# A two-image normalise, project and window-ratio kernel: edge halves, adding stores and wide logs put elsewhere in the order, and the last chunk worked in parts

## Chip, cores, metric

One Trainium2 chip, all 8 cores, each on its own two images of the batch of 16; nothing is exchanged. The metric is the device time of the slowest core in microseconds.

## What is computed

For x of shape (16, 56, 56, 384), in fp32, two layers, cut to what matters here:

```python
xn = group_norm(x)                       # 32 groups
x_h = shift_rows(xn) @ w_h + b_h         # each channel shifted by -2..2 rows
x_c = xn @ w_c + b_c
a = softmax(mlp(mean(2 * x_h + x_c)))    # gates, per image and channel
x = x + ((a0 + a1) * x_h + a2 * x_c) @ w_p + b_p

v = group_norm(x)
s = box_sum(v, width 5)
num = box_sum(s * s, channels 20)
d = box_sum(box_sum(v * v, width 5), channels 20)
x = x + nan_to_num(num / (d * norm), nan=1.0)
```

## The kernel before

Channels lie on partitions, in three tiles of 128 (KT = 3); an image is cut into 7 chunks of 8 rows (448 pixels). The first layer's weights are folded into one product per image, so a chunk costs three projections (`project:c.n`, 16 matmuls each) on TensorE, and ScalarE copies each out of PSUM into x1 and takes its square for the statistics (`keep:c.n`).

The second layer works on a chunk in these pieces. VectorE's scans make the sums over the width: `window` from x1, `energy` from the squares. ScalarE makes the squares (`square`) and squares the sums (`ssq`) once `fix` on VectorE has mended the cut ones. The sums over 20 channels are matmuls with a band matrix, fp32, or, for the numerator of most chunks of image 0, in two bfloat16 halves, of which `low` (VectorE) writes the lower. Channels near a border of two tiles need rows of the other tile: `edges` copies 19 to 38 partitions of both quantities (q = 0 the squared sums for the numerator, q = 1 the energy for the denominator) by DMA into an edge buffer, of which there are two in turn, and `edge` (VectorE, the edge half) writes its lower bfloat16 half. SyncE issues the copies in image 0; in image 1 it shares them with GpSimd. TensorE then does `tile:c.n` (one channel tile, denominator and numerator) or, in image 1, `dens:c` and `nums:c` (all three). ScalarE turns a denominator into its reciprocal by Ln and Exp, by tile (`tile`, 448 elements) or wide (`logs`, 1344). `quotient` or `ratio` on VectorE multiplies by the numerator into one of three ratio buffers, and GpSimd adds the buffer to the output in HBM with a DMA of 703.5 KB that accumulates (the adding store; x1 has been stored there before by SyncE). The last chunk adds x1 on VectorE and is stored by SyncE.

The order on each engine is written out by hand. A list of words is walked by all engines, and each picks what is its own, in that order; across engines only semaphores hold. `ROUND_BOTH` has the second image's projections beside the first image's windows (`@2` marks work of image 1, as 2), `ROUND_LAST` the rest. END is 6, A is 4, Z is 5. `done` counts chunks over both images, 0 to 13. An engine whose next instruction waits stands, with all behind it. So the place of `edge`, which waits for DMAs, in the words decides what of VectorE stands behind it, and the place of an adding store what stands behind it on GpSimd.

```python
        f"tile:{c}.0 tile:{c}.1 tile:{c}.2 window:{c + 2} square:{c + 2} quotient:{c}.0 quotient:{c}.1 quotient:{c}.2 "
        f"project:{c + 2}.0 keep:{c + 2}.0 fix:{c + 2} ssq:{c + 2} project:{c + 2}.1 energy:{c + 2} keep:{c + 2}.1 "
```

Waits that matter below: `window` of a chunk of image 0 waits until the tile two chunks earlier is done (it overwrites those sums); `tile:c` waits for `edge:c`; the Ln of a chunk waits until the adding store of three chunks earlier has landed (its ratio buffer); `copy_edges` waits for `ssq` and `energy` of its chunk.

Of the kernel before, what the change touches and what calls it, by code (L numbers as in the profile page):

```python
# [155 lines left out]
def build(nc, g, at, xP, whT, whsT, wcT, w_p, w_r1, w_r2, vecs, blob, ones, outP):  # L156
# [26 lines left out]
    END = CHUNKS - 1  # L183
    EDGES, EDGE_N = edge_rows(C)
# [7 lines left out]
    with ctx:  # L192
# [313 lines left out]
        s_ep = [sem(f"edges_copied_by_pool{b}") for b in range(2)]  # L506
        s_el = sem("edges_low_written")
# [8 lines left out]
        s_last = sem("last_out_stored")  # L516

        def wait(eng, s, value):
# [21 lines left out]
        ) + tuple(  # L540
            f"tile:{c}.0 tile:{c}.1 tile:{c}.2 window:{c + 2} square:{c + 2} quotient:{c}.0 quotient:{c}.1 quotient:{c}.2 "
            f"project:{c + 2}.0 keep:{c + 2}.0 fix:{c + 2} ssq:{c + 2} project:{c + 2}.1 energy:{c + 2} keep:{c + 2}.1 "
            f"edges:{c + 2} project:{c + 2}.2 keep:{c + 2}.2 "
            + f"low:{c + 2} " + (f"window:{END} square:{END} " if c == END - 3 else "")
            + f"window:{c + 2}@2 edge:{c + 2}" for c in range(END - 2)) + (
            f"project:{END}.0 keep:{END}.0 fix:{END} ssq:{END} project:{END}.1 energy:{END} keep:{END}.1 edges:{END} "
            f"project:{END}.2 keep:{END}.2",)

# [7 lines left out]
        ) + tuple(f"dens:{c} nums:{c} logs:{c} energy:{c + 2} edge:{c + 1} ssq:{c + 2} edges:{c + 2} ratio:{c} "  # L556
                  f"fix:{c + 3} square:{c + 3}" for c in range(CHUNKS))
        BY_CHUNK = ("low", "square", "window", "fix", "ssq", "energy", "edges", "edge", "tile", "quotient", "dens", "nums", "logs", "ratio")
# [404 lines left out]
        def _(dve):  # L963
# [36 lines left out]
            def do(it, i):  # L1000
# [267 lines left out]
                elif what == "ratio":  # L1268
# [4 lines left out]
                    for n in range(KT):  # L1273
                        if c == CHUNKS - 1:
                            dve.wait_ge(s_num, KT * done + n + 1)
                            dve.wait_ge(s_rec, GM + c + n + 1)
# [246 lines left out]
```

## Time and profile before

| what | us |
|---|---|
| three runs, median (lowest to highest) | 324.6 (323.76 to 325.21) |
| the profiled execution, its own time | 307.44 |
| its slowest core, span | 305.6 |
| the other cores, spans | 301.0 to 304.4 |
| VectorE busy in that span | 226.2 (74%) |
| TensorE busy | 257.7 (84%) |
| ScalarE busy | 198.5 (65%) |

The profile is of one execution, on the core that took longest. The span runs from the first to the last instruction; the profiled execution's own time is a little longer. The engines' shares are means over stages that differ: up to about 57 us loading and setup, to 134 the first image's projections, to 228 both images together, and from there the second image's windows alone.

### The profile page before, as it was taken

What the parts mean: (1) busy time and instruction counts of PE and PEld (TensorE: products, weight loads), DVE (VectorE), ACT (ScalarE), POOL (GpSimd) and SP (SyncE); (2) the same over time, 40 slices, a digit from 0 to 9 for tenths busy, and PEclk for the clock granted to TensorE, in tenths of its full rate; (3) what the DMA queues carried; (4) which work ended last, traced back from release to release, by engine and by line L of the source; (5) the groups of instructions that cost most, each with busy time, mean ns of one, the idle gap of its engine ahead of it and who ended that gap; (6) DMA issues with size and microseconds to landing.
All of it is one profiled execution on the core that took longest, in us unless ns stands there. A gap on an engine that the chain in (4) does not pass through costs nothing.

```text
span 305.6 us, 4051 instructions; the slowest of 8 cores (301.0 to 305.6 us)
## 1 busy us (share of the span) xinstructions
PE 257.7 (84%) x1260; PEld 135.3 (44%) x1260; DVE 226.2 (74%) x445; ACT 198.5 (65%) x386; POOL 78.2 (26%) x133
## 2 busy tenths in 40 slices
PE   0087999899999999999999997987958678899960
PEld 0065566455555556645545443543523323444420
DVE  2668459558755836567989798989978869999760
ACT  3534243575656667559887768686677978999540
POOL 5934700033120316301232210411020214232210
PEclk9999559999999997999999999999997999999995
DMA  7999920557988163491347567266700639778793
GB/s 220 279 314 279 179 74 6 180 133 189 230 240 254 53 212 95 167 290 46 97 138 155 131 128 196 17 141 136 195 9 11 79 59 174 131 123 125 123 149 114
DMA packets 25138, 44.85 MB, mean 147 GB/s; under 512 B 5850, under 2 KB 19640, under 8 KB 25117
## 3 DMA queue, kind: packets, MB, share of 16 engines
q1 hardware_dynamic: 20109, 33.53, 37.8%
q0 software_dynamic: 5008, 11.07, 23.8%
q8 instruction: 10, 0.16, 0.3%
q14 instruction: 11, 0.09, 0.1%
HBM read 13.46 MB, written 19.45 MB: 108 GB/s over the span
## 4 chain that ended last, share of the span: by engine, by line
PE 29%; DVE 27%; issue 16%; DMA 11%; SPq 9%; ACT 5%; POOL 1%; DVEq 0%; ACTq 0%; POOLq 0%
PE ps_md L1434 21%; DVE sums L1230 7%; DMA stg<-in_xP 5%; SPq L643 4%; DMA edge<-sums 4%; DVE sums L1207 3%; DMA sh<-hl 2%; DVE hl L1230 2%; SPq L591 2%; PE ps_p L1377 2%; SPq L649 2%; DVE w L1266 1%; PE ps_md L1338 1%; DVE xin L1278 1%; DVE edge L1259 1%
## 5 line engine op out<-in xcount | busy, mean ns | idle before, releaser
L1434 PE MATMUL ps_md<-hl,w 128*128 128x448 f16 (+1 forms) x378 | 80.0, 356 | 1.4 <-DVE w L1165 1.4
L1434 PE MATMUL ps_md<-sh,w 128*128 128x448 f16 (+3 forms) x294 | 63.5, 355 | 2.0 <-ACT x L887 2.0
L591 POOL DMA_DIRECT2D sh<-hl x84 | 40.4, 492 | 90.3 <-PE ps_md L1434 74.9
L1434 PEld LDWEIGHTS ps_md<-hl,w 128*128 128x128 f16 x378 | 37.0, 99 | 38.0 <-DVE w L1165 2.7
L1434 PEld LDWEIGHTS ps_md<-sh,w 128*128 128x128 f16 (+1 forms) x294 | 28.5, 98 | 28.9 <-ACT x L887 2.6
L887 ACT ACTIVATE x<-ps_md,yb 128x448 f32<-128x448 f32 x42 | 26.4, 628 | 21.8 <-PE ps_md L1434 16.1
L1327 PE MATMUL ps_md<-sums,cst 128*128 128x448 f32 x60 | 27.6, 564 | 5.1 <-ACT stg L928 3.1
L1010 DVE BATCH_NORM_STATS2 st<-xin 128x6 f32<-128x448 f32 x27 | 15.1, 614 | 15.3 <-DMA xin<-in_xP 15.3
L1230 DVE TENSOR_TENSOR_SCAN sums<-xq 128x464 f32<-128x464 f32 x24 | 25.2, 1105 | 0.4 <-ACT xq L902 0.4
L892 ACT ACTIVATE squared<-x 128x448 bf16<-128x448 f32 x42 | 24.2, 577 | 1.3
L902 ACT ACTIVATE xq<-x,nb,rs 128x448 f32<-128x448 f32 x30 | 20.5, 747 | 0.0
L1207 DVE TENSOR_TENSOR_SCAN sums<-x 128x464 f32<-128x464 f32 x18 | 18.9, 1106 | 0.1
L914 ACT ACTIVATE sums<-sums,nb,rs 128x464 f32<-128x464 f32 x18 | 12.6, 762 | 8.5 <-DVE sums L1217 8.5
L1302 PE MATMUL ps_nums<-x 128*128 128x96 f32 x18 | 4.2, 427 | 16.5 <-DMA x<-in_w_r 16.5
L1259 DVE TENSOR_TENSOR edge<-edge 64x928 bf16<-64x928 f32 x10 | 12.0, 1196 | 7.3 <-DMA edge<-sums 7.2
L1327 PEld LDWEIGHTS ps_md<-sums,cst 128*128 128x128 f32 x60 | 11.2, 194 | 11.9 <-ACT stg L928 4.0
L1327 PE MATMUL ps_nums<-hl,cst 128*128 128x448 f32 x24 | 10.3, 552 | 4.2 <-DVE stg L1266 1.9
L868 ACT CAST hl<-xin 128x1344 f16<-128x1344 f32 x6 | 7.9, 1309 | 8.5 <-DMA xin<-in_xP 8.5
L1402 PE MATMUL ps_nums<-arena,xin 128*128 128x384 f16 (+1 forms) x72 | 12.6, 327 | 0.0
L1207 DVE TENSOR_TENSOR_SCAN arena<-x 128x464 f32<-128x464 f32 x12 | 12.5, 1103 | 0.0
L1327 PE MATMUL ps_nums<-sums,cst 128*128 128x448 f32 x24 | 10.2, 548 | 1.9 <-DVE stg L1278 1.2
L1327 PE MATMUL ps_md<-hl,cst 128*128 128x448 f32 x24 | 10.2, 546 | 1.4 <-ACT stg L928 1.3
(203 smaller groups left out, 448.6 us busy)
## 6 DMA issues: line engine op xcount, KB each, us to landing
out_xP<-x SPq DMA_DIRECT2D x13, 703.5 KB, 5.1
xin<-in_xP SPq DMA_DIRECT2D x9, 672.0 KB, 6.6
sh<-hl SPq DMA_DIRECT2D x84, 56.0 KB, 2.5
out_xP<-w POOLq DMA_DIRECT2D x5, 703.5 KB, 7.4
out_xP<-xin POOLq DMA_DIRECT2D x4, 703.5 KB, 7.3
out_xP<-stg POOLq DMA_DIRECT2D x4, 703.5 KB, 7.1
sums<-in_xP SPq DMA_DIRECT2D x4, 672.0 KB, 12.9
hl<-stg SPq DMA_DIRECT2D x3, 672.0 KB, 7.4
```

The source lines that it names most:

```text
L591: eng.dma_start(sh[row:row + EACH, SLOT[c], parts, 2:2 + CPX], hl[place:P:SHIFT_PERIOD, tiles, src_parts, a:a + CPX]).then_inc(ready[SLOT[ ...
L887: nc.scalar.activation(x1_rows(n, c), pixels(ps_m[m % 2][:, a:a + CPX]), ACT.Identity, bias=yb[:, n:n + 1], scale=1.0 / WS, accum_out=st1[ ...
L892: nc.scalar.activation(pixels(squared[:, :]), x1_rows(n, c), ACT.Square, accum_out=st1[:, n, 1, c:c + 1]).then_inc(s_st1, 1)
L902: nc.scalar.activation(rows_of(squares(done)[:, kt, :], LEAD), x1_rows(kt, c), ACT.Square, bias=nb1[:, kt:kt + 1], scale=rs1[:, kt:kt + 1] ...
L914: ins = nc.scalar.activation(buffer(done)[0][:, 0, kt, :], window_sums(done)[:, kt, :], ACT.Square, bias=nb5[:, kt:kt + 1], scale=rs1[:, k ...
L1010: ins = nc.vector.bn_stats(st0[:, kt, d, :], src[:, kt, :])
L1207: nc.vector.tensor_tensor_scan(window_sums(done)[:, kt, :], x1[:, c, kt, LEAD:ROW], x1[:, c, kt, 0:SLAB], 0.0, ALU.add, ALU.subtract).then ...
L1230: nc.vector.tensor_tensor_scan(buffer(done)[0][:, 1, kt, :], squares(done)[:, kt, LEAD:ROW], squares(done)[:, kt, 0:SLAB], 0.0, ALU.add, A ...
L1259: nc.vector.tensor_tensor(high(down), up, high(up), ALU.subtract).then_inc(s_el, 1)
L1327: nc.tensor.matmul(bank(done, n, q), k("band32"), windows(S[:, q, n, :]), start=True, stop=False)
L1402: last = nc.tensor.matmul(fold_ps[c % len(fold_ps)][0:rows_n, 0:C], left[:, t, lp, kt * P:kt * P + rows_n], wp16[:, t, rp, :], start=(e == ...
L1434: last = nc.tensor.matmul(ps_m[m % 2][:, 0:CPX + e], w16[0:k_rows, i, f, wpart, n * P:(n + 1) * P], rhs, start=(t == 0), stop=(t == len(te ...
```

## The change

It alters the order of words and a few conditions.

1. In `ROUND_BOTH` the edge half of chunk c+1 stands behind the quotients of chunk c (before, that of chunk c+2 closed the round); `fix` stands right behind `window`, `ssq` behind the second `keep` instead of the first. Around the last chunk of image 0 the same is done.
2. Chunks 5 and 6 of image 0 are done by `dens`, `nums`, `logs` and `ratio` (one wide Ln and Exp) instead of three tiles. The numerator of chunk 6 stays fp32.
3. The adding stores have a word of their own, `add`, which stands behind the chunk's projections in `ROUND_BOTH`, and behind the next `edges` in `ROUND_LAST`.
4. The last chunk (done 13): its energy edges are copied as soon as the energy is there, its squared sums' edges after `ssq`, with an edge half each (`edge_q`, `edge`); its first two denominators are begun one chunk earlier (`ahead`), in banks that are free; its numerator's bands are done in bfloat16 halves, for which VectorE writes one more `low`.

```diff
+        def den_bank(done, n):
+            if done == LAST:
+                return (ps_m[0], ps_p, ps_m[1])[n][:, 0:CPX]
+            return (ps_dens[:, n, :] if done >= WIDE else ps_den[(KT * done + n) % 2])[:, 0:CPX]
...
-            f"tile:{c}.0 tile:{c}.1 tile:{c}.2 window:{c + 2} square:{c + 2} quotient:{c}.0 quotient:{c}.1 quotient:{c}.2 "
-            f"project:{c + 2}.0 keep:{c + 2}.0 fix:{c + 2} ssq:{c + 2} project:{c + 2}.1 energy:{c + 2} keep:{c + 2}.1 "
-            f"edges:{c + 2} project:{c + 2}.2 keep:{c + 2}.2 "
-            + f"low:{c + 2} " + (f"window:{END} square:{END} " if c == END - 3 else "")
-            + f"window:{c + 2}@2 edge:{c + 2}" for c in range(END - 2)) + (
+            f"tile:{c}.0 tile:{c}.1 tile:{c}.2 window:{c + 2} fix:{c + 2} square:{c + 2} quotient:{c}.0 quotient:{c}.1 "
+            f"quotient:{c}.2 edge:{c + 1} project:{c + 2}.0 keep:{c + 2}.0 project:{c + 2}.1 keep:{c + 2}.1 ssq:{c + 2} energy:{c + 2} "
+            f"edges:{c + 2} project:{c + 2}.2 keep:{c + 2}.2 add:{c} low:{c + 2} "
+            + (f"window:{c + 2}@2" if c < END - 3 else f"window:{END} fix:{END} square:{END}")
+            for c in range(END - 2)) + (
...
-            f"tile:{A}.2@1 ssq:0 energy:0 edge:{END}@1 quotient:{A}.2@1 edges:0 tile:{Z}.0@1 square:1 fix:1 "
-            f"tile:{Z}.1@1 quotient:{Z}.0@1 window:{END} quotient:{Z}.1@1 tile:{Z}.2@1 edge:0 quotient:{Z}.2@1 ssq:1 "
-            f"energy:1 edges:1 tile:{END}.0@1 quotient:{END}.0@1 tile:{END}.1@1 quotient:{END}.1@1 tile:{END}.2@1 "
-            f"quotient:{END}.2@1 fix:2 square:2",
+            f"tile:{A}.2@1 ssq:0 energy:0 edges:0 quotient:{A}.2@1 edge:{END}@1 add:{A}@1 dens:{Z}@1 nums:{Z}@1 square:1 "
+            f"logs:{Z}@1 fix:1 window:{END} ratio:{Z}@1 edge:0 ssq:1 energy:1 edges:1 add:{Z}@1 dens:{END}@1 nums:{END}@1 "
+            f"logs:{END}@1 ratio:{END}@1 add:{END}@1 fix:2 square:2",
...
+                  + f"nums:{c} logs:{c} energy:{c + 2} " + (f"low:{END} edge_q:{END} " if c == END - 1 else "")
+                  + f"edge:{c + 1} ssq:{c + 2} edges:{c + 2} ratio:{c} add:{c} "
...
             wait(eng, s_el, done - 1)
+            eng.wait_ge(s_tap, done + 1)
+            if done == LAST:
+                for kt, first, count, row in rows:
+                    eng.dma_start(buffer(done)[1][row:row + count, 1, :],
+                                  buffer(done)[0][first:first + count, 1, kt, :]).then_inc(last_copied, 16)
             eng.wait_ge(s_sq, done + 1)
...
-                if done < CHUNKS - 1 and q == 0:
+                if (done < CHUNKS - 1 or done == LAST) and q == 0:
...
+                elif what == "ahead":
+                    pe.wait_ge(s_tap, LAST + 1)
+                    for n in range(KT - 1):
+                        own_channels(LAST, n, 1)
```

The order on VectorE in one round of the two-image stage, before (from the second window sum of a round to the next low half; L1207 is a window sum, L1266 the quotients, L1217 the fix, L1230 and L1238 the energy, L1249 the low half, L1259 the edge half):

```order
L1207 SCALAR_TENSOR_TENSOR arena<-x 128x464 x3
L1259 TENSOR_TENSOR edge<-edge 64x928
L1207 SCALAR_TENSOR_TENSOR sums<-x 128x464 x3
L1266 SCALAR_TENSOR_TENSOR xin<-ps_nums,xin 128x8x56 x3
L1217 TENSOR_TENSOR sums<-sums,cut 128x24x2 x2
L1230 SCALAR_TENSOR_TENSOR sums<-xq 128x464 x3
```

And after the change, at the same place (L1224, L1290, L1234, L1247 and L1283 are the window sum, quotients, fix, energy and edge half):

```order
L1224 SCALAR_TENSOR_TENSOR arena<-x 128x464 x3
L1224 SCALAR_TENSOR_TENSOR sums<-x 128x464 x3
L1234 TENSOR_TENSOR sums<-sums,cut 128x24x2 x2
L1290 SCALAR_TENSOR_TENSOR xin<-ps_nums,xin 128x8x56 x3
L1283 TENSOR_TENSOR edge<-edge 64x928
L1247 SCALAR_TENSOR_TENSOR sums<-xq 128x464 x3
```

The edge half went from between the window sums to behind the next quotients, and the fix ahead of them.

GpSimd's DMAs between the images, before, from the adding store of chunk 4 to that of chunk 0 of image 1 (L753 and L762 are adding stores, L643 edge copies, of chunks 0, 1 and 2 of image 1):

```order
L753 DMA out_xP<-xin 128x1407
L643 DMA sh<-hl 10x2x464
L643 DMA sh<-hl 9x2x464
L753 DMA out_xP<-stg 128x1407
L643 DMA edge<-sums 10x2x464
L643 DMA edge<-sums 9x2x464
L753 DMA out_xP<-w 128x1407
L643 DMA edge<-sums 10x2x464
L643 DMA edge<-sums 9x2x464
L762 DMA out_xP<-xin 128x1407
```

And after the change (L779 adding stores, L666 edge copies):

```order
L666 DMA sh<-hl 10x2x464
L666 DMA sh<-hl 9x2x464
L779 DMA out_xP<-xin 128x1407
L666 DMA edge<-sums 10x2x464
L666 DMA edge<-sums 9x2x464
L779 DMA out_xP<-stg 128x1407
L779 DMA out_xP<-w 128x1407
L666 DMA edge<-sums 10x2x464
L666 DMA edge<-sums 9x2x464
L779 DMA out_xP<-xin 128x1407
```

Each store went behind the copies that followed it, and those of chunks 5 and 6 now follow each other.

TensorE's end, after the change, from the denominators of chunk 12 to the first numerator of chunk 13 (L1351 is a band in fp32, L1346 and L1347 its bfloat16 halves, L1356 an edge band); before, both chunks' denominators and numerators followed each other whole, all bands fp32:

```order
L1351 MATMUL ps_md<-sums,cst 128x448 x3
L1356 MATMUL ps_md<-edge,one 128x448 x3
L1351 MATMUL ps_md<-sums,cst 128x448
L1351 MATMUL ps_p<-sums,cst 128x448
L1351 MATMUL ps_nums<-sums,cst 128x448 x3
L1356 MATMUL ps_md<-edge,one 128x448
L1356 MATMUL ps_p<-edge,one 128x448
L1356 MATMUL ps_nums<-edge,one 128x448 x3
L1351 MATMUL ps_md<-sums,cst 128x448
L1356 MATMUL ps_md<-edge,one 128x448
L1346 MATMUL ps_nums<-sums,one 128x448
L1347 MATMUL ps_nums<-w,one 128x448
```

Two bands and two edge bands of the last chunk's denominators now stand ahead of, and among, the numerators of the chunk before.

## Rows read from the trace of the kernel before

**Rows 1.** The page's first line
```profile
span 305.6 us, 4051 instructions; the slowest of 8 cores (301.0 to 305.6 us)
```

**Rows 2.** Busy us by stage: PE, PEld, DVE, ACT, POOL; clock, DMA share, GB/s
```profile
188.00:204.00 16.00, 14.89 (x73) 7.28 (x71) 14.14 (x18) 12.16 (x27) 4.58 (x8) 1.00 0.53 112
```

**Rows 3.** Waits of 137 to 225 us: total, times, longest
```profile
ACT sums L914 <- DVE sums L1217: 8.5, 4, 2.3
...
DVE edge L1259 <- DMA edge<-sums: 5.2, 4, 2.2
```

**Rows 4.** VectorE's timeline, one round: start, us, instruction, idle before
```profile
174.95 3.16 DVE L1207 TENSOR_TENSOR_SCAN sums<-x 128x464 f32<-128x464 f32 x3
178.02 1.66 DVE L1266 SCALAR_TENSOR_TENSOR xin<-ps_nums,xin 128x448 f32<-128x448 f32 x3
179.60 0.32 DVE L1217 TENSOR_TENSOR sums<-sums,cut 128x48 f32<-128x48 f32 x2
179.83 3.15 DVE L1230 TENSOR_TENSOR_SCAN sums<-xq 128x464 f32<-128x464 f32 x3
...
183.26 1.60 DVE L1249 TENSOR_TENSOR w<-sums 128x1392 bf16<-128x1392 f32 x1
...
188.88 1.20 DVE L1259 TENSOR_TENSOR edge<-edge 64x928 bf16<-64x928 f32 x1 [0.96 <-DMA edge<-sums]
```

**Rows 5.** ScalarE's timeline, single pieces
```profile
184.59 0.61 ACT L928 ACTIVATE stg<-ps_md,tinyc 128x448 f32<-128x448 f32 x1
...
187.99 2.06 ACT L902 ACTIVATE xq<-x,nb,rs 128x448 f32<-128x448 f32 x3
...
213.90 0.62 ACT L887 ACTIVATE x<-ps_md,yb 128x448 f32<-128x448 f32 x1
...
259.79 1.38 ACT L948 ACTIVATE stg<-ps_md,tinyc 128x1344 f32<-128x1344 f32 x1 [0.29 <-PE ps_md L1332]
...
262.43 2.09 ACT L914 ACTIVATE hl<-arena,nb,rs 128x464 f32<-128x464 f32 x3
```

**Rows 6.** VectorE's timeline, between the images and two rounds after
```profile
227.98 0.20 DVE L1171 TENSOR_REDUCE mp<-st 128x6 f32<-128x42 f32 x1 [1.37 <-ACT squared L892]
...
246.70 1.19 DVE L1259 TENSOR_TENSOR sh<-sh 64x928 bf16<-64x928 f32 x1 [3.74 <-DMA sh<-hl]
...
253.48 0.32 DVE L1217 TENSOR_TENSOR arena<-arena,cut 128x48 f32<-128x48 f32 x2
...
260.08 0.32 DVE L1217 TENSOR_TENSOR arena<-arena,cut 128x48 f32<-128x48 f32 x2
```

**Rows 7.** GpSimd's timeline, an adding store and the edge copies behind it
```profile
238.89 0.86 POOL L753 DMA_DIRECT2D out_xP<-xin  x1 [14.13 <-DVE xin L1266]
239.66 1.29 POOL L643 DMA_DIRECT2D sh<-hl  x2
```

**Rows 8.** DMA: landing times of the stores into the output; the software queue's row
```profile
DMA to landing us min/median/max: 4.6/7.2/8.6
...
q0 software_dynamic: 1009, 3.78, 78.9%
```

**Rows 9.** TensorE's timeline: projections of a chunk, then a tile, then projections
```profile
157.30 1.49 PE L1434 MATMUL ps_md<-sh,w 128*128 128x448 f16 x7
...
166.40 0.91 PE L1327 MATMUL ps_md<-sums,cst 128*128 128x448 f32 x2
...
171.10 1.49 PE L1434 MATMUL ps_md<-sh,w 128*128 128x448 f16 x7
...
181.17 0.37 PE L1322 MATMUL ps_nums<-sums,one 128*128 128x448 bf16 x1
```

**Rows 10.** TensorE's timeline, the last chunk's first numerator
```profile
292.58 0.92 PE L1327 MATMUL ps_nums<-sums,cst 128*128 128x448 f32 x2
```

**Rows 11.** VectorE's timeline, the last two chunks' quotients
```profile
289.90 1.69 DVE L1278 SCALAR_TENSOR_TENSOR w<-ps_nums,w 128x448 f32<-128x448 f32 x3
293.91 0.63 DVE L1278 SCALAR_TENSOR_TENSOR xin<-ps_nums,xin 128x448 f32<-128x448 f32 x1 [2.31 <-PE ps_nums L1332]
```

More of the change, by code:

```diff
@@ L551, in build @@
             f"moments1 tile:{A}.0@1 quotient:{A}.0@1 tile:{A}.1@1 gather norm1 fix:0 square:0 quotient:{A}.1@1 "
-            f"tile:{A}.2@1 ssq:0 energy:0 edge:{END}@1 quotient:{A}.2@1 edges:0 tile:{Z}.0@1 square:1 fix:1 "
-            f"tile:{Z}.1@1 quotient:{Z}.0@1 window:{END} quotient:{Z}.1@1 tile:{Z}.2@1 edge:0 quotient:{Z}.2@1 ssq:1 "
-            f"energy:1 edges:1 tile:{END}.0@1 quotient:{END}.0@1 tile:{END}.1@1 quotient:{END}.1@1 tile:{END}.2@1 "
-            f"quotient:{END}.2@1 fix:2 square:2",
-        ) + tuple(f"dens:{c} nums:{c} logs:{c} energy:{c + 2} edge:{c + 1} ssq:{c + 2} edges:{c + 2} ratio:{c} "
+            f"tile:{A}.2@1 ssq:0 energy:0 edges:0 quotient:{A}.2@1 edge:{END}@1 add:{A}@1 dens:{Z}@1 nums:{Z}@1 square:1 "
+            f"logs:{Z}@1 fix:1 window:{END} ratio:{Z}@1 edge:0 ssq:1 energy:1 edges:1 add:{Z}@1 dens:{END}@1 nums:{END}@1 "
+            f"logs:{END}@1 ratio:{END}@1 add:{END}@1 fix:2 square:2",
+        ) + tuple(f"dens:{c} " + (f"ahead:{END} " if c == END - 1 else "")
+                  + f"nums:{c} logs:{c} energy:{c + 2} " + (f"low:{END} edge_q:{END} " if c == END - 1 else "")
+                  + f"edge:{c + 1} ssq:{c + 2} edges:{c + 2} ratio:{c} add:{c} "
                   f"fix:{c + 3} square:{c + 3}" for c in range(CHUNKS))
-        BY_CHUNK = ("low", "square", "window", "fix", "ssq", "energy", "edges", "edge", "tile", "quotient", "dens", "nums", "logs", "ratio")
+        BY_CHUNK = ("edge_q", "add", "ahead", "low", "square", "window", "fix", "ssq", "energy", "edges", "edge", "tile", "quotient", "dens", "nums", "logs", "ratio")
         def items(words, i):
@@ L629, in shifts, with copy_edges @@
                     shift(eng, i, d, moves, ready)
-        def copy_edges(eng, i, c, rows, copied):
+        def copy_edges(eng, i, c, rows, copied, last_copied):
             done = CHUNKS * (i - 1) + c
@@ L694, in do @@
                 elif what == "edges":
-                    copy_edges(sp, i, c, EDGES if i < B else EDGES[0::2], s_e)
-                elif what == "ratio" and c == CHUNKS - 1:
+                    copy_edges(sp, i, c, EDGES if i < B else EDGES[0::2], s_e, s_le)
+                elif what == "ratio" and CHUNKS * (i - 1) + c == LAST:
                     for kt in range(KT):
@@ L747, in do @@
                         clear_pads(r, s_rz)
-                elif what == "quotient" and n == KT - 1:
+                elif what == "edges" and i == B:
+                    copy_edges(pool, i, c, EDGES[1::2], s_ep, s_lep)
+                elif what == "add" and CHUNKS * (i - 1) + c < LAST:
                     done = CHUNKS * (i - 1) + c
@@ L752, in do @@
                     pool.wait_ge(s_st[c], 16 * i)
-                    pool.dma_start(out_v[i - 1, c], ratio(done), accum_op=ALU.add).then_inc(s_acc[done % len(ratios)], 16)
-                elif what == "edges" and i == B:
-                    copy_edges(pool, i, c, EDGES[1::2], s_ep)
-                elif what == "ratio" and c < CHUNKS - 1:
-                    done = CHUNKS * (i - 1) + c
-                    pool.wait_ge(s_st[c], 16 * i)
-                    pool.wait_ge(s_rat, GM + KT * (c + 1))
                     pool.dma_start(out_v[i - 1, c], ratio(done), accum_op=ALU.add).then_inc(s_acc[done % len(ratios)], 16)
@@ L1479, in do @@
                             own_channels(done, n, 0)
+                        if done == LAST - 1:
+                            pe.wait_ge(s_lel, 1)
+                            for n in range(KT - 1):
+                                near_channels(LAST, n, 1)
                         for n in range(KT):
```

84 lines of the change are left out of this document (53 added, 31 removed), and 2 rows, old and new, of the table ROUND_BOTH.

## The prediction

> **What bounds the kernel now.** I read the whole first: the slowest core spans 305.6 us [rows 1], and the profiled execution took 307.44 us; the sum below is made against that. The three shown runs have a median of 324.6 us, 17.2 us (5.6%) above it, and nothing in the trace says where those go; at the end I scale by 324.6/307.44 = 1.056. Then the stage where both images are in work: in the 16 us from 188 to 204, TensorE is busy 14.89 and VectorE 14.14 [rows 2]. The busy shares don't decide, so I went to the waits. VectorE stands four times, 5.2 us, before the edge halves (L1259) because the edge rows are still being copied, and ScalarE stands 8.5 us before the squares of the sums (L914) for VectorE's fix (L1217) [rows 3]. VectorE's own list of one round shows why this is the bound: from 174.95 until the edge half at 188.88 it has one gap, the 0.96 before that half [rows 4]. Without the gap a round is about 14.2 us of work: 188.88 - 0.96 - 174.95 = 12.97, and 1.24 for the half. TensorE needs less: three projections 9.1 us (157.30 to 166.40), a tile 4.7 (166.40 to 171.10), 13.8 together [rows 9]. ScalarE's parts are 3.4 for three Ln/Exp pairs (184.59 to 187.99), 2.0 for squares, three keeps at about 1.3 and 2.0 for the squared sums [rows 5]: 11.3.
>
> Between the images VectorE waits 3.74 us at the edge half at 246.70 [rows 6]. The copies for it were issued by GpSimd at 239.66, right behind an adding store issued at 238.89 [rows 7]; such a store takes 7.2 us in the middle to land [rows 8], so until 246.1, and VectorE is released 0.6 later. After that, rounds repeat every 6.6 us (253.48 to 260.08) [rows 6].
>
> **The two-image stage: -5.8 us.** The half of chunk c+1 now stands behind the quotients of chunk c, a round after its copies were issued, so its gap goes. The first window sum of the stage still has to wait for the first tile's numerators, because it overwrites their input: TensorE is through with that tile at about 157.5 (its next projection starts at 157.30 [rows 9]). From there four rounds of 14.2 put the last one at 200.1. Its parts without a last window sum are 11.1 (211.2); then window 3.07, fix 0.24, energy 3.4, window 3.07, edge half 1.24 (times from [rows 4]) give 222.2 for the moments of the second image. They stood at 227.98 [rows 6], behind a further 1.37 on ScalarE's statistics. That last wait goes too: with the fix moved up, ScalarE no longer stands for it, and the statistics follow TensorE's last projection, at 157.5 + 4 x 13.8 + 9.1 less a little, by about 1.5 plus one 2.0 of squares: before 222.
>
> Covers that this needs: TensorE may start tile c+1 only after its edge half, now 3.07 + 0.24 + 1.6 + 1.24 = 6.1 us into VectorE's round. A tile starts at least 4.7 before the round, so the half is done 10.9 after it and wanted at 13.8: 2.9 us of cover. The adding stores, moved behind the projections' shift copies on GpSimd, are issued 3 to 7 us later; the ring of three ratio buffers wants them two rounds (28 us) later, so I cost that at nothing. If that cover were gone, ScalarE's Ln would wait.
>
> **Between the images: -3.5 us.** Copies of chunk 0's edges now go ahead of the adding store on GpSimd, which removes the 3.74 [rows 6]. Wide logs for chunks 5 and 6 replace six pairs of 1.13 (6.8 us, [rows 5]) by two of 2.64 (259.79 to 262.43, [rows 5]), 1.5 us less on ScalarE, and let all numerators and denominators of a chunk be done in one go. The new order has a wait of its own: from the end of the norm ScalarE must do squares 2.0, the last pair 1.1, squared sums 2.0, squares 2.0 and the wide pair 2.6 = 9.7; VectorE in that time has 0.24 + 0.55 + 3.4 + 0.6 + 1.24 + 0.24 + 3.07 = 9.3. I take 0.4 for it. The norm's own start gains about 0.2. From the moments to the fix of chunk 2 were 253.48 - 227.98 = 25.5; now 22.0. Bounds: -1.5 (a TensorE slower after standing idle delays the wide logs) to -4.
>
> **Two adding stores together: +1.7 us.** They are put last in each word list, so those of chunks 5 and 6 come out one behind the other, both after the copies of chunk 1's edges and before those of chunk 2's. By the sums so far, chunk 1's energy ends at 222.2 + 20.3 = 242.5, the stores are issued at about 243.7 and 244.7, and the first lands 7.2 later [rows 8], at 250.9. What the second adds: the software queue had 78.9% of 31 us for 3.78 MB [rows 8], so 24.5 us, and a store of 703.5 KB (0.72 MB) has 4.7 of it: 255.6. Copies issued behind it land 0.5 later, as at 246.70: 256.1. VectorE comes to that half at 244.2 + 0.24 + 3.4 + 1.24 + 1.65 + 0.24 + 3.4 = 254.4. Stall 1.7. From then one store a round (6.6 us) against 4.7 of queue time drains it. Bounds: 0 (the two overlap) to 4.2 (the second takes a full 7.2).
>
> **The end: -0.2 us.** The last numerator's bands in bfloat16 halves: now 0.92 for two fp32 passes [rows 10], then two at about 0.2 each from start to start (0.37 with its pipeline end, [rows 9]), so 0.35 less ahead of each result. But the first result alone lies on the path: behind it stand three quotient-and-add pairs of 1.2 us on VectorE, and the numerators wait for the quotients of chunk 5 (289.90 to 291.5, [rows 11]). These come about 1.2 later, because TensorE does two of the last energy bands (0.75 each) and their edge passes first, of which only 0.6 was idle before. VectorE's low half (1.5 us, as at 183.26 [rows 4]) and the small energy half (0.6) fit where it stood for the last edge copies. First ratio: before at 293.91 [rows 11], then 0.2 earlier. Bounds: +1.0 (two more issues of about 0.8 on SyncE before the last copies) to -0.8.
>
> **Sum.** -5.8 - 3.5 + 1.7 - 0.2 = -7.8, so 299.6 for the profiled time; times 1.056 that is -8.2 on 324.6: **316.4 us**.
>
> **Rivals.** *The two stores don't hold up the copies.* If both land within 8.6 us, the longest landing here [rows 8], of the second's issue, that is 253.3, before VectorE asks. Then -9.5, 314.6 us. For it: stores pipeline. Against: copies issued 0.8 behind one landed just after it [rows 7]. On the price of a store the Trainium skill (DMA: Bandwidth & Descriptors, Anatomy of one DMA) has 2.0 us plus the bytes at 436 GB/s, which makes an estimate of 3.7 us for 703.5 KB; the row has 7.2, and by 3.7 the stall would be nothing and the result this rival's.
>
> *The wait moves to the low half.* ScalarE now squares the sums after the second keep: in a round that begins with a tile at P, the second projection is done at P + 10.8, keep P + 12.1, squares P + 14.1, and VectorE asks at P + 4.8 + 9.5 = P + 14.3. Only 0.2 of slack. If it is a microsecond late in each of four rounds, 4 us come back: -3.8, 320.6 us. For it: the slack. Against: VectorE's 14.2 is the longer period, so the slack grows by 0.4 a round.
>
> *Slower: the software queue never drains.* Place: edge halves of the second image from chunk 2. With s us of queue per store, the first stall is 2s - 10.4 and, for s over 6.6, each of the four following rounds loses s - 6.6. At s = 8.6 [rows 8] that is 6.8 + 8 = 14.8 against 9.5 gained: +5.3, 330 us. It decides from s = 7.7. Against: 4.7 by the queue's row.
>
> *Nothing comes of it.* The shown runs are 5.6% longer than the profiled one; if TensorE is what is longer there, its 13.8 becomes 14.6 and bounds the round. Even then its waits go, so this gives about half, 320; no change at all needs that and the late low half together.
>
> **Chances.** Forecast 0.50; stores overlap 0.17; low half late 0.18; slower queue 0.05; no change 0.10. A change of 0.5% (1.6 us) is about what a measurement can tell. Faster 0.86 (the first three, and a little for mixed cases), same 0.08, slower 0.06. The range reaches from the overlap rival with the larger bounds of the ends (313.5) to the late low half with a little more (321.8).
>
> **What would show it.** Right: no VectorE wait for copies in the two-image stage, moments near 222, the half at 246.70 without its 3.7, the fix of chunk 2 near 244, one wait of 1 to 3 us at the half two rounds later, rounds of 6.6 around it. Wrong: waits of VectorE on ScalarE's squared sums, TensorE waiting for edge halves, or more than one wait behind the adding stores. If the moments stand later than 225, the first step has failed and with it most of the forecast.

## The result, and the profile after

The changed kernel is slightly slower: 1.0085 times the time of the kernel before, with a 95% interval of [1.0049, 1.0121]. The medians of 22 runs each were 330.16 us after and 325.28 us before; the forecast was 316.4, 2.5% under the 324.6 of before. The medians, like that 324.6, hold executions that a disturbance lengthens by 6 to 7% in either kernel, and the ratio leaves these out: the factor 1.056 of the prediction measured nothing of the kernel.

The first line of the page after stands against [rows 1]:

```profile
span 308.3 us, 4045 instructions; the slowest of 8 cores (302.6 to 308.3 us)
```

This is 2.7 us more where the sum had -7.8. VectorE's two longest waits that end between 137 and 225 us (total, times, longest) are now these:

```profile
DVE arena L1266 <- ACT sums L931: 1.3, 1, 1.3
DVE sums L1224 <- PE ps_nums L1356: 0.9, 1, 0.9
```

No wait for edge rows is in the list; the four of [rows 3] are gone, as forecast. The rounds take 14.4 us each, where 14.2 was forecast (173.35, 187.72, 202.09 on VectorE's timeline, where [rows 4] has the same instruction):

```profile
173.35 3.13 DVE L1224 TENSOR_TENSOR_SCAN sums<-x 128x464 f32<-128x464 f32 x3
...
187.72 3.13 DVE L1224 TENSOR_TENSOR_SCAN sums<-x 128x464 f32<-128x464 f32 x3
...
202.09 3.13 DVE L1224 TENSOR_TENSOR_SCAN sums<-x 128x464 f32<-128x464 f32 x3
```

But then VectorE's timeline of 220 to 270 us, against [rows 6]:

```profile
223.44 1.19 DVE L1283 TENSOR_TENSOR edge<-edge 64x928 bf16<-64x928 f32 x1
229.32 0.20 DVE L1188 TENSOR_REDUCE mp<-st 128x6 f32<-128x42 f32 x1 [4.70 <-ACT squared L909]
...
246.67 1.20 DVE L1283 TENSOR_TENSOR sh<-sh 64x928 bf16<-64x928 f32 x1
...
252.92 0.32 DVE L1234 TENSOR_TENSOR arena<-arena,cut 128x48 f32<-128x48 f32 x2
...
267.17 1.19 DVE L1283 TENSOR_TENSOR edge<-edge 64x928 bf16<-64x928 f32 x1 [3.89 <-DMA edge<-sums]
```

VectorE had done its work of the stage at 224.6 and waited 4.70 for the statistics; the moments come at 229.32, not near 222. The prediction had called moments later than 225 the sign that its first step failed. The half that waited 3.74 has no wait, but one two rounds and more later waits 3.89. To see what the statistics waited for, follow the chain back: ScalarE's keep stood 7.75 us for TensorE, and TensorE's projections of chunk 6 (L1458) show why:

```profile
207.57 1.87 PE L1458 MATMUL ps_md<-hl,w 128*128 128x448 f16 x9
215.69 2.77 PE L1458 MATMUL ps_md<-sh,w 128*128 128x448 f16 x7 [6.25 <-issue]
218.26 3.22 PE L1458 MATMUL ps_md<-hl,w 128*128 128x448 f16 x9
221.31 1.49 PE L1458 MATMUL ps_md<-sh,w 128*128 128x448 f16 x7
```

TensorE stood 6.25 us ahead of the first matmul that reads shift rows. "issue" names no releaser, so I looked at who writes those rows. SyncE's queue in that stretch:

```profile
197.66 3.30 SPq L666 DMA_DIRECT2D edge<-sums  x4
201.06 8.81 SPq L609 DMA_DIRECT2D sh<-hl  x10
```

and GpSimd's:

```profile
196.23 2.94 POOL L609 DMA_DIRECT2D sh<-hl  x6 [13.45 <-PE ps_md L1458]
199.16 0.94 POOL L779 DMA_DIRECT2D out_xP<-stg  x1
```

The store at 199.16 (chunk 2's) is one of the four that the change moved; the row of the store itself says that it landed 7.9 us later, at 207.1. SyncE began its ten copies at 201.06, inside that time, and took 8.81 us to issue them. Their own row (one copy's issue in ns, min/median/max; then us to landing) against the same ten before:

```profile
L609 SPq DMA_DIRECT2D sh<-hl x10: 592/596/2430, 201.1 to 209.0; - x10
...
DMA to landing us min/median/max: 2.0/2.8/6.6
```

```profile
L591 SPq DMA_DIRECT2D sh<-hl x10: 577/579/620, 202.0 to 207.6; - x10
...
DMA to landing us min/median/max: 2.0/2.3/2.5
```

(The second fence is the kernel before.) Read copy by copy, this is two things. Here are the first copy, the next six and the last three:

```profile
L609 SPq DMA_DIRECT2D sh<-hl x1: 2430/2430/2430, 201.1 to 201.1; - x1
DMA to landing us min/median/max: 5.0/5.0/5.0
...
L609 SPq DMA_DIRECT2D sh<-hl x6: 593/596/927, 203.5 to 207.1; - x6
DMA to landing us min/median/max: 2.0/2.4/3.1
...
L609 SPq DMA_DIRECT2D sh<-hl x3: 592/597/908, 207.7 to 209.0; - x3
DMA to landing us min/median/max: 5.3/6.1/6.6
```

The first copy, issued 1.9 us behind the store of chunk 2, held SyncE for 2.43 us. The copies between were nearly as quick as before. The last three were issued behind the next adding store, that of chunk 3:

```profile
L779 POOL DMA_DIRECT2D out_xP<-w x1: 869/869/869, 207.5 to 207.5; - x1
...
DMA to landing us min/median/max: 7.7/7.7/7.7
```

The last copy was issued at 209.0 and landed 6.6 us later, at 215.6: TensorE went on at 215.69. Had it landed in 2.3 us, the median of before, this would have been at 211.3. TensorE was through with chunk 5 at 209.4, so by this estimate about 1.9 us of the 6.25 come from the late issue and 4.4 from the slow landing. In the kernel before, the ten copies were all issued by 208.2, and the next store only at 210.6. Core 1 of this same execution bears it out: its ten copies took 7.06 us to issue, the last was issued 0.1 us behind the next store and landed in 2.4, and TensorE waited 0.58 there. On the other seven cores it waited 4.9 to 6.3. The first two groups behind that wait ran long as well, 2.77 and 3.22 against 1.49 and 1.87, at a lower granted clock: 0.86 as a mean (the last number but two) in the row of busy times of 204 to 228 us. This makes 2.6 us on top of the 6.25.

```profile
204.00:228.00 24.00, 17.75 (x79) 8.45 (x78) 20.39 (x28) 12.36 (x30) 1.26 (x2) 0.86 0.50 127
```

On seven of the eight cores VectorE waits 2.4 to 4.7 us for the statistics.

The span's difference of 2.7 us divides as follows, taken between the same instructions in both traces. Up to the last fold (136.12 before, 137.60 after) +1.48, ahead of everything that the change touches; the same place lies anywhere from 134.15 to 139.97 in the traces below, so I take this as scatter. The stage up to the moments -0.14. The moments to the fix of chunk 2 (25.50 to 23.60) -1.90. From there to chunk 13's energy +3.88, the one stall behind the two adding stores. The last chunk (13.63 to 13.26) -0.37, and what follows the last add -0.25.

### The profile page after: what moved, and what is told of

Same layout as the page of the kernel before. It is cut to its first block, busy times and chain, and to the rows that moved or that the text cites. A ratio compares the mean times of both kernels' runs of the same rounds, so it can differ in the third digit from the quotient of the medians.

```text
span 308.3 us, 4045 instructions; the slowest of 8 cores (302.6 to 308.3 us)
## 1 busy us (share of the span) xinstructions
PE 257.6 (84%) x1260; PEld 135.2 (44%) x1260; DVE 229.4 (74%) x447; ACT 198.3 (64%) x378; POOL 79.7 (26%) x135
## 4 chain that ended last, share of the span: by engine, by line
PE 62%; DVE 12%; DMA 8%; ACT 6%; issue 5%; SPq 3%; POOL 0%; DVEq 0%; ACTq 0%
PE ps_md L1458 40%; PE ps_md L1351 6%; DMA one<-in_ones 5%; PE ps_nums L1426 3%; DVE sums L1247 3%; DMA edge<-sums 3%; SPq L672 2%; PE ps_md L1362 2%; PE ps_nums L1351 2%; PE ps_nums L1356 1%; PE ps_md L1356 1%; PE ps_p L1401 1%; DVE sh L1283 1%; PE ps_nums L1346 1%; DVE hl L1247 1%
## 5 line engine op out<-in xcount | busy, mean ns | idle before, releaser
L1458 PE MATMUL ps_md<-hl,w 128*128 128x448 f16 (+1 forms) x378 | 81.2, 361 | 0.6 <-DVE w L1182 0.6
L1458 PE MATMUL ps_md<-sh,w 128*128 128x448 f16 (+3 forms) x294 | 64.6, 360 | 6.3 <-issue 6.3
L1458 PEld LDWEIGHTS ps_md<-hl,w 128*128 128x128 f16 x378 | 37.6, 100 | 38.1 <-issue 3.8
L1458 PEld LDWEIGHTS ps_md<-sh,w 128*128 128x128 f16 (+1 forms) x294 | 28.7, 99 | 33.7 <-issue 8.0
L1351 PE MATMUL ps_md<-sums,cst 128*128 128x448 f32 x58 | 27.8, 586 | 5.1 <-ACT xin L945 3.9
L1247 DVE TENSOR_TENSOR_SCAN sums<-xq 128x464 f32<-128x464 f32 x24 | 25.2, 1108 | 0.6 <-ACT xq L919 0.4
L1224 DVE TENSOR_TENSOR_SCAN sums<-x 128x464 f32<-128x464 f32 x18 | 18.9, 1104 | 0.9 <-PE ps_nums L1356 0.9
L1351 PEld LDWEIGHTS ps_md<-sums,cst 128*128 128x128 f32 x58 | 11.5, 204 | 11.9 <-issue 8.2
L1426 PE MATMUL ps_nums<-arena,xin 128*128 128x384 f16 (+1 forms) x72 | 14.2, 356 | 0.9 <-DVE xin L1146 0.9
L1283 DVE TENSOR_TENSOR edge<-edge 64x928 bf16<-64x928 f32 (+1 forms) x10 | 11.4, 1141 | 4.1 <-DMA edge<-sums 3.9
L1224 DVE TENSOR_TENSOR_SCAN arena<-x 128x464 f32<-128x464 f32 x12 | 12.5, 1104 | 0.0
L1327 PEld LDWEIGHTS ps_nums<-x 128*128 128x128 f32 x18 | 3.9, 331 | 17.2 <-DMA x<-in_w_r 17.2
L1351 PE MATMUL ps_nums<-hl,cst 128*128 128x448 f32 x24 | 10.0, 551 | 1.7 <-DVE w L1303 1.0
L1356 PE MATMUL ps_md<-edge,one 102*128 102x448 bf16 x29 | 9.6, 377 | 1.8 <-DVE edge L1283 1.8
## 6 DMA issues: line engine op xcount, KB each, us to landing
out_xP<-x SPq DMA_DIRECT2D x13, 703.5 KB, 4.2
out_xP<-w POOLq DMA_DIRECT2D x5, 703.5 KB, 7.3
out_xP<-xin POOLq DMA_DIRECT2D x4, 703.5 KB, 7.3
out_xP<-stg POOLq DMA_DIRECT2D x4, 703.5 KB, 7.5
```

The source lines that it names most:

```text
L1224: nc.vector.tensor_tensor_scan(window_sums(done)[:, kt, :], x1[:, c, kt, LEAD:ROW], x1[:, c, kt, 0:SLAB], 0.0, ALU.add, ALU.subtract).then ...
L1247: nc.vector.tensor_tensor_scan(buffer(done)[0][:, 1, kt, :], squares(done)[:, kt, LEAD:ROW], squares(done)[:, kt, 0:SLAB], 0.0, ALU.add, A ...
L1283: nc.vector.tensor_tensor(high(down), up, high(up), ALU.subtract).then_inc(s_el, 1)
L1351: nc.tensor.matmul(bank(done, n, q), k("band32"), windows(S[:, q, n, :]), start=True, stop=False)
L1356: nc.tensor.matmul(bank(done, n, q), k16(f"edge{n}")[0:EDGE_K, :], windows(high(edges[0:EDGE_K, q, :])), start=False, stop=True).then_inc( ...
L1426: last = nc.tensor.matmul(fold_ps[c % len(fold_ps)][0:rows_n, 0:C], left[:, t, lp, kt * P:kt * P + rows_n], wp16[:, t, rp, :], start=(e == ...
```

## The experiments

In the table, "stage" is the time of the moments against 227.98, less the start's difference at the last fold; "between" is from the moments to the fix of chunk 2 (25.50 before); "pair" is VectorE's wait behind the two adding stores. All from the profiled execution of each kernel. For the run with the stores early there is no ratio; its span of 305.4 us stands against 308.3 after and 305.6 before. The ratios hold for the whole program, the other columns for its slowest core.

| kernel | ratio to before | stage | between | pair |
|---|---|---|---|---|
| after | 1.0085 [1.0049, 1.0121] | -0.1 | 23.6 | 3.9 |
| stores early | not given | -4.8 | 22.2 | 6.4 |
| shift copies first | 1.0274 [1.0212, 1.0335] | +10.3 | 22.2 | 4.0 |
| pair split | 0.9893 [0.9854, 0.9931] | -0.8 | 23.6 | 0 |
| before, stores late | 1.0104 [1.0057, 1.0150] | +5.9 | 25.5 | no pair |
| early and split | 0.9783 [0.9754, 0.9812] | -4.8 | 22.1 | 0 |
| the same, TensorE kept busy | 0.9745 [0.9706, 0.9784] | -4.8 | 21.7 | 0 |
| the same, last chunk as before | 0.9770 [0.9739, 0.9801] | -4.8 | 22.4 | 0 |
| before, new order only | 0.9839 [0.9811, 0.9867] | -4.8 | 24.9 | no pair |
| one store early | 0.9961 [0.9934, 0.9988] | -4.8 | 22.3 | 5.9 |
| one store late | 1.0078 [1.0038, 1.0117] | -0.2 | 23.6 | 3.6 |
| plain stores (wrong result) | 0.9661 [0.9623, 0.9700] | -4.8 | 22.4 | 0 |

**The stores of the stage early.** One edit of the kernel after:

```diff
-            f"quotient:{c}.2 edge:{c + 1} project:{c + 2}.0 ...
-            f"... keep:{c + 2}.2 add:{c} low:{c + 2} "
+            f"quotient:{c}.2 add:{c} edge:{c + 1} project:{c + 2}.0 ...
+            f"... keep:{c + 2}.2 low:{c + 2} "
```

> The changed kernel with the adding stores of the two-image stage back behind the quotients, ahead of the projections' shift copies; all else as changed. Collision theory (the late adding store shares the DMA engines with the shift copies of chunk 6, so these land late): the ten copies of chunk 6 are issued in about 6.3 us instead of 8.8 and land by about 210, TensorE's 6.25 us wait ahead of the last projections shrinks to under 1.5 and the 2.6 us of low clock behind it go too; moments of the second image 6 to 8 us earlier, the time 6 to 8 us shorter than the changed kernel's, so about 2% faster than before. Queue-order theory (the shift copies are late only because they stand on SyncE behind the edge copies of chunk 4): the wait stays at 4 to 6 us and the time as the changed kernel's.

The wait ahead of chunk 6 was gone and the moments stood at 222.59 without a wait. SyncE issued the ten copies at the old pace, and the copies of the edges behind the pair of stores came later still:

```profile
199.01 6.23 SPq L609 DMA_DIRECT2D sh<-hl  x10
```

```profile
222.59 0.20 DVE L1188 TENSOR_REDUCE mp<-st 128x6 f32<-128x42 f32 x1
...
261.59 1.18 DVE L1283 TENSOR_TENSOR edge<-edge 64x928 bf16<-64x928 f32 x1 [6.43 <-DMA edge<-sums]
```

The first store of the pair landed after 10.2 us, the second after 15.2. The place of the loss was right, but the time was not: 6 to 8 us less than the kernel after were expected, and the span fell by 2.9, of which 2.1 lie ahead of the last fold. The stage and what follows it to the fix of chunk 2 won 6.1 us. This wait took back 2.5 of them (it had been 3.9), one of 1.0 on TensorE behind it another 1.0, and the last chunk and the final stores 1.7.

**Shift copies first on SyncE.** The rival was that only the order on the queue is wrong, with the edge copies ahead:

```diff
-            f"edges:{c + 2} project:{c + 2}.2 keep:{c + 2}.2 add:{c} low:{c + 2} "
+            f"project:{c + 2}.2 edges:{c + 2} keep:{c + 2}.2 add:{c} low:{c + 2} "
```

> The changed kernel with SyncE's edge copies issued behind the shift copies of the same chunk instead of ahead of them; adding stores late as changed. Queue-order theory: the shift copies of chunk 6 start at about 195.6 instead of 201 and land by 204 to 205, no TensorE wait, 6 to 8 us gained; the edge half of chunk 4 may wait up to 2 us. Collision theory: the copies start ahead of the adding store and share the DMA engines only with its first part, so most of the wait goes as well, but the later part of the copies is still slowed where the store of chunk 2 is in flight: issue of ten takes over 7 us and a rest of wait of 0 to 2 us stays.

It was the slowest of all. The ten copies still took 8.44 us to issue, and what stands behind them is now late: VectorE waits 19.2 us in all at three edge halves, two of them in the stage (15.2 us) and the third, of 4.0, behind the pair of stores as in the kernel after. TensorE no longer waits for shift rows ahead of chunk 6.

```profile
200.84 8.44 SPq L609 DMA_DIRECT2D sh<-hl  x10
209.38 3.29 SPq L666 DMA_DIRECT2D edge<-sums  x4
```

```profile
DVE edge L1283 <- DMA edge<-sums: 19.2, 3, 7.8
```

So this order is no repair; the stage needs its edge copies ahead. Nor is the other order the cause by itself: the kernel before and the one with the stores early have it, and TensorE does not wait for shift rows there.

**The pair of stores split.**

```diff
-            f"... ssq:1 energy:1 edges:1 add:{Z}@1 dens:{END}@1 nums:{END}@1 "
+            f"... ssq:1 energy:1 add:{Z}@1 edges:1 dens:{END}@1 nums:{END}@1 "
```

> The changed kernel with the adding store of chunk 5 issued ahead of the edge copies of chunk 1 of image 1, so that the stores of chunks 5 and 6 no longer follow each other. If the software queue serves in order: the 3.9 us wait of VectorE at the edge half two rounds later falls under 0.5, and the time is 3 to 4 us shorter than the changed kernel's; TensorE's wait ahead of the last projections stays. If that wait came from the edge copies themselves (SyncE's part), it stays at 3 to 4 us and the time too.

The two stores, now one round apart, landed in 7.3 and 7.6 us, and no edge half waits there; the stage's own loss stayed (4.07 at the moments). The ratio fell by 1.9%, about 5.9 us, where 3 to 4 were expected; the wait of the profiled core had been 3.9, and on the other cores of the kernel after it was 3.2 to 5.7.

**The kernel before with its stores late.** The stores of the two-image stage get the place that the change gave them, and nothing else changes:

```diff
-                elif what == "quotient" and n == KT - 1:
+                elif what == "add":
...
-            + f"low:{c + 2} " + (f"window:{END} square:{END} " if c == END - 3 else "")
+            + f"add:{c} low:{c + 2} " + (f"window:{END} square:{END} " if c == END - 3 else "")
```

> The kernel before with only one thing changed: its adding stores of the two-image stage stand behind the projections' shift copies. Collision theory: the shift copies of chunk 6 take 8 to 9 us to issue and land 5 to 6 us behind their last issue, TensorE waits for them 2 to 4 us ahead of chunk 6 and runs the first projection behind at the low clock (2.6 us), so the kernel is 3 to 6 us slower than before. Queue-order theory: within 1 us of before. Neutral theory of the forecast (late stores cost nothing): within 1 us of before.

Late stores cost 1.0% in the old order too, but not as expected, by another victim: VectorE's waits for edge copies there grow from 5.2 us [rows 3] to 11.1, the longest from 2.2 to 4.3, while the shift copies suffer little (6.75 us to issue) and TensorE has no wait for them. Their last copy landed in 2.3 us: the next adding store was issued only at 215.1, 5.4 us behind it.

**Both repairs together.** The first and the third edit:

> The kernel after with both edits that helped or showed something: the adding store of each chunk of the two-image stage back behind its quotient, and the second adding store of the pair moved ahead of the last edge operation of the round before. Theory (each stall has a cause of its own, and the pair's stall took back what the early stores gave): the moments come near 222 to 223 us, no wait of more than 1 us at the edge half behind the pair, stores land in 7 to 8 us each. Time: 3.6 us less than the run with the early stores alone (its 6.4 us wait shrinks to under 3), or about 5 us below the split alone; 0.965 to 0.985 of the kernel before. Rival (the store moved ahead finds the software queue still full, because everything before it comes 6 us earlier): its wait only moves one edge half back, and the time is that of the split alone, 0.989.

The page and VectorE's timeline of this kernel:

```profile
span 298.9 us, 4045 instructions; the slowest of 8 cores (295.5 to 298.9 us)
```

```profile
224.27 0.20 DVE L1188 TENSOR_REDUCE mp<-st 128x6 f32<-128x42 f32 x1
...
246.39 0.32 DVE L1234 TENSOR_TENSOR arena<-arena,cut 128x48 f32<-128x48 f32 x2
...
253.00 0.32 DVE L1234 TENSOR_TENSOR arena<-arena,cut 128x48 f32<-128x48 f32 x2
```

Stage -4.8 (forecast -5.8), from moments to fix 22.1 (forecast 22.0), stall 0, last chunk 13.26 against 13.63, -0.4 (forecast -0.2). From the fix of chunk 2 to chunk 13's energy it takes 29.85 us, exactly as before. The time is 2.2% below the kernel before. No edge half waits from there on, so the rival, that the wait only moves one edge half back, is out.

**TensorE kept busy.** To this kernel, 8 matmuls whose results nobody reads ahead of the gather of the second image's moments, and 10 ahead of the density passes that follow:

```diff
+                    if i == B:
+                        pe.wait_ge(s_me, GM * B)
+                        keep_busy(8, one16)
                     pe.wait_ge(s_m1, i)
...
                         pe.wait_ge(s_me, GM * B)
+                        keep_busy(10, one16)
```

> As the run with early and split stores, and 8 matmuls whose results nobody reads ahead of the mask gather of the last chunk's moments, and 10 ahead of the six fp32 density passes behind the moments, so that TensorE is not idle there. Theory (the idle time ahead of them is why these six passes took 4.1 to 4.8 us instead of 2.4): they take 2.4 us, and the stretch from the moments to the fix of chunk 2 gets 1 to 2 us shorter; 0 to 2 us less in all. Rival (the clock is lowered by something else, or the extra matmuls delay the real ones): no gain, or 0.5 to 1 us more.

The six passes without them and with them:

```profile
230.86 3.99 PE L1351 MATMUL ps_md<-sums,cst 128*128 128x448 f32 x6 [2.20 <-ACT xin L945]
```

```profile
230.76 2.52 PE L1351 MATMUL ps_md<-sums,cst 128*128 128x448 f32 x6 [1.75 <-ACT xin L945]
```

and the granted clock (the last number but two) from 228 to 253 us, in the same order:

```profile
228.00:253.00 25.00, 21.97 (x65) 9.73 (x63) 23.95 (x41) 23.14 (x30) 6.35 (x9) 0.88 0.64 97
```

```profile
228.00:253.00 25.00, 21.22 (x70) 9.61 (x69) 24.36 (x43) 23.43 (x30) 6.41 (x10) 1.00 0.68 98
```

So the idle time ahead was the reason for the low clock. On the path only 0.4 us is left of it (VectorE's ratio of chunk 5 waits 0.31 instead of 0.72), less than the 1 to 2 expected, and the two ratios' intervals overlap: the clock is shown, a gain in time is not. Of the versions with a right result this one has the lowest ratio.

**The last chunk as before.** Part 4 of the change undone in the kernel with both repairs (no `ahead`, `low`, `edge_q`, one group of copies, fp32 bands):

```diff
-            if done == LAST:
-                return (ps_m[0], ps_p, ps_m[1])[n][:, 0:CPX]
...
-        ) + tuple(f"dens:{c} " + (f"ahead:{END} " if c == END - 1 else "")
...
+        ) + tuple(f"dens:{c} " + ""
```

> As the run with early and split stores, but the last chunk as in the kernel before: no copies of the energy edges apart, one edge operation, num bands in fp32 in one piece. Forecast of the end was -0.2 us, and the profile of the changed kernel showed -0.35 us from the tap of chunk 13 to the last add: so undoing it costs 0.2 to 0.5 us, too little for the timing to tell from nothing. Rival (TensorE's num bands in halves save a full wait of VectorE at the end): 1 us or more.

0.9770 against 0.9783: nothing that a timing can tell. The trace has 13.49 us for the last chunk instead of 13.26. VectorE's wait ahead of the first result is longer with fp32 bands (2.2 instead of 0.9), but the one ahead of chunk 12's ratio is shorter by about as much (0.3 instead of 1.6).

**The new order alone.** The kernel before with only its word list of the two-image stage changed, the stores where they were:

```diff
-            + f"window:{c + 2}@2 edge:{c + 2}" for c in range(END - 2)) + (
+            f"quotient:{c}.2 edge:{c + 1} project:{c + 2}.0 keep:{c + 2}.0 project:{c + 2}.1 keep:{c + 2}.1 ssq:{c + 2} energy:{c + 2} "
...
```

> The kernel before with only the order of the two-image stage changed: edge halves a round later, fixes and sums of squares with them; the adding stores where they were, the chunk logs and the last chunk as before. Theory (the order is worth what the first step said, once the stores stay early): moments near 222 us instead of 227.98, the 3.7 us wait at the edge half behind them still there, and 5 to 6 us less: 0.981 of the kernel before, 0.975 to 0.990. Rival (the gain is taken back behind the moments, by the pair of adding stores or the same wait grown longer): 0.99 to 1.0.

The moments came at 222.46, and the wait between the images stayed:

```profile
240.62 1.19 DVE L1259 TENSOR_TENSOR sh<-sh 64x928 bf16<-64x928 f32 x1 [3.68 <-DMA sh<-hl]
```

This part alone is worth 1.6%. Wide logs, stores behind the copies and the last chunk add 0.6% (0.9783 against 0.9839), once the pair is split; the two intervals just touch, so this is at the edge of what the timing can tell.

**One store.** Of the four late stores of the stage only one, that of chunk 2, has changed sides with chunk 6's six shift copies on GpSimd. Two kernels, from the kernel after: this one early and three late; and this one late and three early.

```diff
+            f"quotient:{c}.2 " + (f"add:{c} " if c == END - 4 else "") + f"edge:{c + 1} project:{c + 2}.0 ...
+            f"... keep:{c + 2}.2 " + ("" if c == END - 4 else f"add:{c} ") + f"low:{c + 2} "
```

> The kernel after with one adding store of the two-image stage back behind its quotient: that of chunk 2, the only one that the change moved behind chunk 6's shift copies on GpSimd. The other three stay late, the pair is as in the kernel after. Theory (this one transfer, in flight while SyncE issues its ten shift copies, is the stage's whole loss): SyncE's ten issues take 6.2 us again instead of 8.8, TensorE does not wait 6.3 us ahead of chunk 6, moments at 222.6 to 224.3 us instead of 229.32, and time and pair stall as in the run with all stores early: span 304 to 306, 0.990 to 1.003 of the kernel before. Rival (the late stores load the queues everywhere, as they did in the kernel before with its stores late): the wait shrinks by half at most, moments later than 226.

> The reverse: all adding stores of the two-image stage early but that of chunk 2. Theory: moments 228 to 230 us, the 6 us wait of TensorE ahead of chunk 6 and the slow issue of SyncE as in the kernel after, 1.003 to 1.012 of the kernel before. Rival (it takes several late stores): moments before 226.

With this one store early, SyncE needs 6.36 us for its ten copies, TensorE does not wait and the moments stand at 223.88. With only this one late, everything is back (its moments stand at 231.66, but its last fold is 3.85 us later than before, so the stage gives -0.2):

```profile
203.43 8.32 SPq L609 DMA_DIRECT2D sh<-hl  x10
```

```profile
218.08 2.77 PE L1458 MATMUL ps_md<-sh,w 128*128 128x448 f16 x7 [6.27 <-issue]
```

```profile
231.66 0.20 DVE L1188 TENSOR_REDUCE mp<-st 128x6 f32<-128x42 f32 x1 [4.67 <-ACT squared L909]
```

Moving this one transfer of 703.5 KB is enough for the whole loss of the stage. It acts together with the next one, of chunk 3, which this kernel issues at 209.85: SyncE's last two copies, issued at 210.5 and 211.1, landed after 6.9 us each, the six ahead of them after 2.0 to 2.5.

**Plain stores.** The kernel after, with all its stores where they are, but writing instead of adding. It leaves out x1 for those chunks, so its result is wrong and it serves to measure only:

```diff
-                    pool.dma_start(out_v[i - 1, c], ratio(done), accum_op=ALU.add)...
+                    pool.dma_start(out_v[i - 1, c], ratio(done))...
```

> The kernel after with its stores at the same places, writing the result plainly instead of adding it to what lies in memory (the residual of image 1 and 2 is left out for those chunks, so the work is less by the reading). Theory of the size (the adding is what makes a store take 7 to 8 us and two of them 12 to 15): a plain store of the same 703 KB lands in 4 to 5 us, SyncE's ten issues take 6.2 to 7.5 us, the wait ahead of chunk 6 shrinks below 2 us and that of the edge half behind the pair below 1 us: 5 to 9 us less than the kernel after, about 0.98 of the kernel before. Rival (it is the bytes of a store and their place in the queue, not the adding): landings of 6 to 7 us, waits within 1 us of the kernel after, and the same time as it.

```profile
L609 SPq DMA_DIRECT2D sh<-hl x10: 592/596/620, 201.2 to 207.0; - x10
...
DMA to landing us min/median/max: 2.0/2.3/2.5
```

```profile
L779 POOL DMA_DIRECT2D out_xP<-stg x4: 547/567/577, 198.8 to 280.2; - x4
...
DMA to landing us min/median/max: 3.6/4.7/6.8
```

At the same place in the queue the store no longer disturbs SyncE's copies; TensorE waits 0.21 us there, and no edge half waits behind the pair, whose two stores landed in 5.8 and 6.8 us. The plain store of chunk 2 landed after 4.7 us, at 203.5, so it was in flight for 2.3 us of SyncE's copies, not 6.0. The first copy, 2.4 us behind it (1.9 in the kernel after), took 0.62 us to issue and 2.5 to land, instead of 2.43 and 5.0: there the adding makes the difference. The last copies were issued ahead of the next store here, so that they came in time; what a plain store close ahead would do to them, no run shows. By the Trainium skill (DMA: Bandwidth & Descriptors, Anatomy of one DMA), 2.0 us plus the bytes at 436 GB/s gives an estimate of 3.7 us for this size. The plain stores' lowest, 3.6, is near it; no adding store of any run landed in under 6.3.

The ratio, 0.9661, is also below that of both repairs, 0.9783. Stage, pair and last chunk are alike in the two; what differs is the end. From the last add it takes 6.4 us here and 9.4 there, because SyncE's three last stores, issued while the adding store of chunk 12 is in flight, land in 2.4 to 3.7 us instead of 6.3 to 7.1. So the adding stores also cost 2 to 3 us at the end (it takes 8.4 in the kernel after).

## Why the prediction was wrong

**What failed** is one sentence of the first step: that the adding stores, moved behind the shift copies on GpSimd, cost nothing. Their own deadline, the ring of ratio buffers, was indeed far off. I asked who waits for the store and not whom the store delays while it is in flight. The flight of chunk 2's store now reached into SyncE's issue of the ten copies for chunk 6, which TensorE needs at once, and stretched it from 6.23 to 8.81 us; that put the last three copies into the flight of chunk 3's store. SyncE's last copy landed at 215.6, TensorE waited 6.25 us, and the stage gave -0.1 instead of -5.8. The rows for it were shown before: landing times of 7.2 us [rows 8], and copies behind a store that land just after it [rows 7].

**Two-image stage, the rest of the step.** Right in mechanism: the edge-half waits went, the low half waits no longer than before (1.3 and 0.2 us), and in the seven kernels without the collision the stage gives -4.8. Of the missing 1.0, the period gives 0.5: 14.37 a round, not 14.2, three times up to the last round's window sum. The rest of that round and the pieces behind it took another 0.5 more than the sum had.

**Between the images.** -3.5 was forecast and -1.9 came; with the stores early and split it is -3.4. The wait of 3.74 went, as said. About 1.0 of the 1.5 us lost is the bound that the prediction named, TensorE slower after standing idle: in the kernel after, the density passes took 4.82 us behind an idle 3.90 (3.99 behind 2.20 with the stores early and split, 2.42 where the clock is full), and VectorE waits 1.72 us for chunk 5's logs instead of 0.72. The other 0.5 is ScalarE, which comes late from the statistics to the first logs of chunk 4. The late moments made the idle time longer and ScalarE late, so it is the same failure again.

**Two adding stores together.** Right in place and cause, but the term was mis-sized: 1.7 forecast, 3.9 measured, within its bounds (0 to 4.2), and 5.9 to 6.4 where the moments came earlier. The first store of the pair took 9.3 us instead of 7.2. The second landed 4.0 us behind it, so the 4.7 us of queue time for the second were not too little; it is the first that took longer, with the second behind it. Of the 2.2 us missing, 1.4 are this, 0.6 is that VectorE came sooner, and the copies landed 0.2 later behind the stores. They do land behind both.

**The end.** -0.2 forecast, -0.4 in the trace, too small for the timing.

**The rivals.** "The stores don't hold up the copies" is out. "The wait moves to the low half" did not happen. The software queue that never drains did not either: one half waits, and rounds of 6.6 us follow. (Its first stall works out as 2s - 10.2 from the prediction's own times, not 2s - 10.4, which changes nothing.) What decided stood in no rival.

With the failed sentence put right and the pair split, the change gives 6.7 us on 307 us, against 7.8 in the sum. What stays open is the inside of the mechanism: whether an adding store holds SyncE's issue by its descriptors, by the reading of memory, or in the DMA engines' own queues. For the stretched issue the runs show that adding makes the difference, not how. For the slow landings of the last three copies they show an adding store close ahead, not what a plain one there would do.

## What to carry to other kernels

A transfer that is moved has two prices: who waits for it, and who issues or receives something else while it is in flight. Lay its whole flight (issue to landing) over the new place and look for small copies that are needed at once, on the other queues too. And keep two long transfers of one queue apart when copies with a deadline stand behind them: one list entry earlier was worth 1.9%.

## What the runs showed of the hardware

- With an adding store of 703.5 KB from GpSimd issued 1.9 us ahead, one SyncE issue of a small copy took 2.43 us instead of 0.6; behind a plain store of the same size at the same place it took 0.62. Copies issued up to 1.5 us behind the next adding store landed in 5.3 to 6.6 us instead of 2.0 to 2.5.
- In the two-image stage adding stores landed in 6.7 to 8.7 us where SyncE issued no store of x1 within 1.1 us, and in 7.9 to 11.4 where it did. Issued 0.6 us apart, two of them took 7.8 to 11.1 and 12.3 to 15.2 in four kernels; plain ones took 3.6 to 6.8, as a pair 5.8 and 6.8.
- After 2 to 6 us of idle TensorE, matmuls ran at nearly half pace: 2.77 against 1.49 us, 4.82 against 2.42. The granted clock reads 0.86 to 0.88 as a mean over such a stretch, between the two levels of 2.4 and 1.2 GHz, and 1.00 when unread matmuls fill the idle time.
